# A decoder layer: rounding q and k by TensorE, the values' bias moved behind the attention, and one cross attention pair earlier

**Profiler page.** How to read it: one execution, slowest core, us unless ns; L and a number is a source line. 1 busy time by engine, 2 the same in 40 slices (tenths; PEclk the granted TensorE clock), 3 DMA queues, 4 the chain that set the end, 5 groups by cost and what they waited for, 6 DMA issues and landing times.

```text
span 252.8 us, 6548 instructions
## 1 busy us (share of the span) xinstructions
PE 222.9 (88%) x2314; PEld 106.5 (42%) x2314; DVE 214.7 (85%) x436; ACT 181.4 (72%) x274; POOL 160.1 (63%) x347
## 2 busy tenths in 40 slices
PE   5886787899999999989999979999999789888864
PEld 2443425334354544444444533344534233445453
DVE  5599999899999999979989986578896995479994
ACT  4320373755757887778869976988688979999881
POOL 8369988368633595657846767842996852354760
PEclk9999999999999999999999997999999959999999
DMA  5898359338191542603513210452217100000102
GB/s 146 249 304 177 93 192 226 133 73 194 65 177 37 129 96 88 131 0 100 92 65 95 76 27 3 130 135 60 66 52 186 20 5 3 2 23 0 42 25 84
DMA packets 29120, 24.01 MB, mean 95 GB/s; under 512 B 3488, under 2 KB 28704, under 8 KB 29088
## 3 DMA queue, kind: packets, MB, share of 16 engines
q1 hardware_dynamic: 27712, 22.48, 35.2%
q10 hardware_dynamic: 1376, 1.12, 1.4%
HBM read 12.36 MB, written 10.96 MB: 92 GB/s over the span
## 4 chain that ended last, share of the span: by engine, by line
PE 43%; DVE 14%; ACT 10%; DMA 9%; issue 8%; POOL 8%; SPq 6%; DVEq 0%; POOLq 0%; ACTq 0%
PE oacc L995 12%; PE slot L974 7%; ACT prob L791 6%; DMA kst<-scratch 6%; PE slot L944 5%; DVE nmax L1211 3%; DMA qst<-mrows 3%; PE slot_single L1017 3%; PE oacc L853 2%; PE slot L1052 2%; SPq L411 2%; PE slot_single L880 2%; SPq L526 2%; SPq L538 2%; PE slot_single L1004 1%
## 5 line engine op out<-in xcount | busy, mean ns | idle before, releaser
L791 ACT ACTIVATE prob<-slot 128x1024 f32<-128x1024 f32 (+1 forms) x112 | 111.2, 1021 | 29.6 <-PE slot L974 28.8
L1211 DVE TENSOR_REDUCE nmax<-slot 128x2 f32<-128x768 f32 (+1 forms) x96 | 78.2, 862 | 4.9 <-PE slot L953 4.3
L995 PE MATMUL oacc<-prob,vst 128*32 128x512 f32 (+3 forms) x640 | 64.1, 486 | 1.5 <-POOL prob L671 0.9
L671 POOL TENSOR_SCALAR_AFFINE_SELECT prob<-prob 128x512 f32<-128x512 f32 (+1 forms) x80 | 44.0, 558 | 26.3 <-ACT prob L791 25.0
L944 PE MATMUL slot<-kst,qst 48*128 48x512 bf16 (+3 forms) x256 | 30.9, 300 | 4.8 <-DVE nmax L1211 1.7
L974 PE MATMUL slot<-qst,kst 50*128 50x512 bf16 (+3 forms) x256 | 29.8, 303 | 2.6 <-ACT prob L791 1.2
L1204 DVE TENSOR_REDUCE nmax<-slot 128x8 f32<-128x616 f32 x32 | 24.8, 794 | 7.0 <-PE slot L944 6.3
L953 PE MATMUL slot<-maskb,shiftb 64*128 64x128 bf16 (+2 forms) x320 | 23.8, 226 | 0.0
L995 PEld LDWEIGHTS oacc<-prob,vst 128*32 128x32 f32 x640 | 14.2, 109 | 17.1 <-issue 9.6
L1207 DVE TENSOR_REDUCE nmax<-slot 128x4 f32<-128x1024 f32 x16 | 19.5, 1218 | 0.7 <-PE slot L953 0.7
L944 PEld LDWEIGHTS slot<-kst,qst 48*128 48x128 bf16 x256 | 9.5, 94 | 24.8 <-ACT prob L791 9.2
...
## 6 DMA issues: line engine op xcount, KB each, us to landing
...
qst<-mrows SPq DMA_DIRECT2D x64, 4.0 KB
...
```

What stands on the lines that cost most here:

```text
L671: nc.gpsimd.affine_select(out=blocks, in_=blocks, compare_op=ALU.is_ge, fill=0.0, base=0, pattern=pattern, channel_multiplier=-1).then_inc ...
L791: nc.scalar.activation(prob[u % 2][0:rows, c, :], slots[SLOT[slot]][0:rows, :, :].rearrange("p e t -> p (e t)"), ACT.Exp).then_inc(slot_re ...
L995: mm = nc.tensor.matmul(oacc[32 * c:32 * c + 32, kt * P:T], vst[u % NV][:, kt, c, :], prob[u % 2][:, n, col:col + T - kt * P], start=(h == ...
L1211: last = nc.vector.tensor_reduce(nm[:, :, j, i], s[:, :, col:col + keys], AX.X, ALU.max, negate=True)
```

**Timings so far.**

- median of 3 runs: 255.73 us
- the profiled execution: 254.49 us, span 252.8 us
- TensorE busy: 222.9 us, 88%
- VectorE busy: 214.7 us, 85%
- ScalarE busy: 181.4 us, 72%
- GpSimd busy: 160.1 us, 63%
- chain that ended last: TensorE 43%, VectorE 14%, ScalarE 10%, DMA 9%, issue 8%, GpSimd 8%

**Task.**

```python
x = x + _L0_attn_ref(_layernorm(x, axis=-1), L0_attn_qkv_w, L0_attn_qkv_b, L0_attn_proj_w, L0_attn_proj_b)
x = x + _L0_xattn_ref(_layernorm(x, axis=-1), ctx_1024, ctx_1024, L0_xattn_Wq, L0_xattn_bq, L0_xattn_Wk, L0_xattn_bk, L0_xattn_Wv, L0_xattn_bv, L0_xattn_Wo, L0_xattn_bo)
x = x + _L0_ffn_ref(_layernorm(x, axis=-1), L0_ffn_w1, L0_ffn_b1, L0_ffn_w2, L0_ffn_b2)
...
# self attention, causal; the cross attention is the same without the mask, keys and values from the context
attn = jnp.einsum('bhqd,bhkd->bhqk', q, k) / scale
attn = jnp.where(causal, attn, -jnp.inf)
attn = jax.nn.softmax(attn, axis=-1)
out = jnp.einsum('bhqk,bhkd->bhqd', attn, v)
return out.transpose(0, 2, 1, 3).reshape(Bn, Tn, Cn) @ proj_w + proj_b
...
# feed forward: rmsnorm, rounding of the rows to 8 bits and of the weights to -1, 0, 1, gelu between two products
```

**Change tried.**

- `("cross", 0, 0)` stands between `("self", 3, 0)` and `("self", 3, 1)`.
- For q and k of batches 1 to 3 in the self attention, TensorE adds the product of a rounded part with the negated identity into the bank that holds q or k (`qn`, `kn`), and ScalarE copies the next part from that bank, with the bias. The bank is given back after the third part. VectorE's `qr` and `kr` and GpSimd's `q1`, `q2`, `k1`, `k2` of these batches are gone; batch 0 and the cross attention keep theirs.
- The copies of the values out of PSUM (`vc`, `cvb`) go from VectorE to ScalarE without the bias; the bias is a column that is added to the turned attention (`attnT`).
- In the last batch of the feed forward two of the four sums of squares are taken by VectorE (`fsd`) instead of ScalarE.
- The lists of all engines are ordered anew, and the matmuls on zeros are 16 instead of 22.

```diff
-         ("self", 3, 0), ("self", 3, 1), ("cross", 0, 0), ("cross", 0, 1), ("cross", 1, 0), ("cross", 1, 1),
+         ("self", 3, 0), ("cross", 0, 0), ("self", 3, 1), ("cross", 0, 1), ("cross", 1, 0), ("cross", 1, 1),
...
+PEELED = (("q", 1), ("q", 2), ("q", 3), ("k", 1), ("k", 2), ("k", 3),)
...
 PE_FILL = """
-    turn.1.3 mturn.4.1 score.28.0.1 mturn.28.1 fup.1.0.1 oturn.14.1 fhturn.1.1.4 bturn.3.1 fhturn.2.0.7
-    fhturn.3.0.1 fdown.3.1.1
+    wmean.1 fturn.1.1 fturn.3.4 bturn.3.1 fup.3.0.1 fhturn.2.0.2 fhturn.2.1.4 fdown.2.1.1 fdown.3.1.1
 """
...
 # PE_ORDER, the start
-    turn.0.3 k.0.3 q.0.0 v.0.1 ksel.2 ksum qsel.0 qsum cv.3 score.0.0.1 wmean.2 score.0.1.0 score.0.2.2 turn.1.3
-    score.0.3.1 score.0.4.0 score.1.0.2 q.1.3 k.1.1 mturn.0.3 score.1.1.0 score.1.2.2 v.1.3 score.1.3.1 turn.2.0
+    turn.0.3 k.0.3 q.0.0 v.0.1 ksel.2 ksum qsel.0 qsum ck.3 score.0.0.1 wmean.2 cv.0 score.0.1.1 score.0.2.2
+    score.0.3.0 turn.1.3 score.0.4.1 q.1.3 k.1.2 score.1.0.0 qn.1.0 kn.1.0 score.1.1.1 qn.1.1 mturn.0.0 kn.1.1
...
+neg = sb("neg", [P, P], BF16)
+sqv = sb("sqv", [P, 2, FEAT])
+nc.scalar.activation(neg[:, :], identb[:, :], ACT.Copy, scale=-1.0).then_inc(neg_made, 1)
...
 # write_part
+            if part < 2:
+                eng.wait_ge((part0, part1)[part][n], splits_of(n, job))
+            elif ("qk"[n], job) in PEELED:
+                slot_used(eng, ("qk"[n], job))
+            else:
+                eng.wait_ge(split[n], rests_of(n, job))
...
+        def rests_of(n, job):
+            return sum((n == 0 or kind == "self") and ("qk"[n], m) not in PEELED for m, (kind, _) in enumerate(JOBS[:job + 1]))
...
 # ScalarE
+                elif what in ("q1", "q2", "k1", "k2") and (what[0], event[1]) in PEELED:
+                    n, job, part = int(what[0] == "k"), event[1], int(what[1])
+                    cross = int(JOBS[job][0] == "cross")
+                    bias = bqk_sb[:, 1:2] if n else bq_scaled[:, cross:cross + 1]
+                    act_e.wait_ge(peeled[n], PEELS[n][what[0] + "n", job, part - 1] + 1)
+                    nc.scalar.activation(parts[n][:, part, :], bank((what[0], job))[:, :], ACT.Identity, bias=bias)\
+                        .then_inc((part1[n], read((what[0], job)))[part - 1], 1)
+                elif what == "vc":
...
+                    nc.scalar.activation(vcomp[:, b % 2, :, :, 0:D], bank(("v", job))[:, :].rearrange("p (i h d) -> p i h d", i=NT, d=D),
+                                         ACT.Copy).then_inc(read(("v", job)), 1)
...
-                    turned_attention(act_e, lambda to, of: nc.scalar.activation(to, of, ACT.Copy), event[1])
+                    turned_attention(act_e, lambda to, of, by: nc.scalar.activation(to, of, ACT.Identity, bias=by), event[1])
...
-                    for i in range(2 * p, 2 * p + 2):
+                    for i in range(2 * p, 2 * p + (1 if b == B - 1 else 2)):
                         nc.scalar.activation(sq[:, i, :], act[:, b % 2, i, :], ACT.Square, accum_out=ssum[:, b % 2, i:i + 1])\
                             .then_inc(f_sq, 1)
...
 # TensorE
+                elif what in ("qn", "kn"):
+                    _, job, part = event
+                    n = int(what == "kn")
+                    pe.wait_ge(neg_made, 1)
+                    pe.wait_ge((part0, part1)[part][n], splits_of(n, job))
+                    nc.tensor.matmul(bank((what[0], job))[:, :], neg[:, :], parts[n][:, part, :], start=False, stop=True,
+                                     skip_group_check=True).then_inc(peeled[n], 1)
...
 # VectorE
-                elif what == "vc":
...
-                    nc.vector.tensor_tensor(
-                        vcomp[:, b % 2, :, :, 0:D], bank(("v", job))[:, :].rearrange("p (i h d) -> p i h d", i=NT, d=D),
-                        bv_bc[:, :].rearrange("p (h d) -> p h d", d=D).unsqueeze(1).to_broadcast([P, NT, H, D]), ALU.add)\
-                        .then_inc(read(("v", job)), 1)
...
-                    turned_attention(dve, nc.vector.tensor_copy, event[1])
+                    turned_attention(dve, lambda to, of, by: nc.vector.tensor_scalar(to, of, by, None, ALU.add), event[1])
...
+                elif what == "fsd":
+                    _, b, p = event
+                    t = 2 * p + 1
+                    dve.wait_ge(f_pow, 2 * b - 2)
+                    slot_used(dve, ("fup", b, p))
+                    nc.vector.scalar_tensor_tensor(out=sqv[:, p, :], in0=act[:, b % 2, t, :], scalar=1.0, in1=act[:, b % 2, t, :],
+                                                   op0=ALU.mult, op1=ALU.mult, accum_out=ssum[:, b % 2, t:t + 1]).then_inc(f_sqv, 1)
```

More of the change, by code:

```diff
@@ L81 @@
[L81 to L120, removed]
@@ L121 @@
-    fhturn.1.1.1 fdown.1.0.2 fturn.3.0 bturn.3.3 fup.3.0.0 fup.3.1.2 fdown.1.1.3 fhturn.2.0.1 fhturn.2.1.0
-    fdown.2.0.3 fdown.2.1.2 fhturn.3.0.1 fhturn.3.1.0 fdown.3.0.3 fdown.3.1.2
+    turn.0.3 k.0.3 q.0.0 v.0.1 ksel.2 ksum qsel.0 qsum ck.3 score.0.0.1 wmean.2 cv.0 score.0.1.1 score.0.2.2
+    score.0.3.0 turn.1.3 score.0.4.1 q.1.3 k.1.2 score.1.0.0 qn.1.0 kn.1.0 score.1.1.1 qn.1.1 mturn.0.0 kn.1.1
+    v.1.0 turn.2.3 score.1.2.1 q.2.3 score.1.3.0 score.1.4.2 qn.2.0 prob.0.0.1 qn.2.1 score.2.0.0 prob.0.1.1
@@ new lines @@
+    score.2.1.2 k.2.3 score.2.2.1 score.2.3.0 prob.0.2.2 kn.2.0 value.0.0 prob.0.3.1 v.2.2 mturn.1.0 prob.0.4.1
+    kn.2.1 turn.3.0 score.2.4.2 value.0.1 score.3.0.0 q.3.3 score.3.1.1 prob.1.0.2 value.0.2 score.3.2.0 qn.3.0
+    score.3.3.2 prob.1.1.1 qn.3.1 value.0.3 score.3.4.0 prob.1.2.1 mturn.2.3 score.4.0.2 k.3.3 score.4.1.0
+    prob.1.3.1 score.4.2.2 kn.3.0 value.1.0 score.4.3.1 kn.3.1 prob.1.4.0 score.4.4.2 value.1.1 score.5.0.1
+    prob.2.0.0 mturn.3.3 value.1.2 score.5.1.2 prob.2.1.0 mturn.4.3 value.1.3 score.5.2.1 prob.2.2.0 score.5.3.2
@@ new lines @@
+    value.2.0 prob.2.3.1 score.5.4.0 oturn.0.3 prob.2.4.2 score.6.0.1 prob.3.0.0 value.2.1 prob.3.1.2
+    score.6.1.1 value.2.2 prob.3.2.0 score.6.2.2 prob.3.3.1 value.2.3 score.6.3.0 mturn.5.3 score.6.4.2
+    prob.3.4.1 value.3.0 score.7.0.0 score.7.1.1 prob.4.0.2 value.3.1 mturn.6.3 prob.4.1.0 score.7.2.2 value.3.2
+    prob.4.2.1 score.7.3.0 value.3.3 prob.4.3.2 score.7.4.1 v.3.3 score.8.0.0 prob.4.4.2 score.8.1.1 oturn.1.3
+    mturn.7.0 prob.5.0.2 value.4.0 prob.5.1.0 score.8.2.2 aturn.0.3 prob.5.2.1 score.8.3.0 value.4.1 score.8.4.2
@@ new lines @@
+    prob.5.3.1 prob.5.4.0 oproj.0.3 value.4.2 value.4.3 prob.6.0.1 prob.6.1.2 score.9.0.0 value.5.0 score.9.1.1
+    score.9.2.0 prob.6.2.2 value.5.1 mturn.8.3 prob.6.3.1 score.9.3.2 value.5.2 value.5.3 score.9.4.0
+    score.10.0.1 prob.6.4.2 value.6.0 prob.7.0.0 score.10.1.2 turn.4.3 prob.7.1.1 score.10.2.0 value.6.1
+    score.10.3.2 prob.7.2.1 oturn.2.3 prob.7.3.0 value.6.2 score.10.4.1 prob.7.4.2 score.11.0.0 q.4.3 mturn.9.1
+    value.6.3 score.11.1.2 prob.8.0.0 prob.8.1.1 value.7.0 score.11.2.2 score.11.3.0 value.7.1 value.7.2
@@ new lines @@
+    value.7.3 score.11.4.1 mturn.10.3 prob.8.2.2 score.12.0.0 oturn.3.3 prob.8.3.1 prob.8.4.2 value.8.0
+    score.12.1.0 prob.9.0.1 aturn.1.3 score.12.2.2 prob.9.1.0 score.12.3.1 value.8.1 mturn.11.3 prob.9.2.2
+    score.12.4.0 value.8.2 prob.9.3.1 score.13.0.2 oproj.1.3 prob.9.4.0 score.13.1.1 prob.10.0.2 value.8.3
+    mturn.12.3 value.9.0 prob.10.1.0 score.13.2.2 value.9.1 prob.10.2.1 score.13.3.0 value.9.2 prob.10.3.2
+    score.13.4.1 value.9.3 turn.5.3 score.14.0.0 prob.10.4.2 score.14.1.1 mturn.13.3 oturn.4.0 prob.11.0.2
@@ new lines @@
+    score.15.0.1 q.5.3 prob.11.1.0 score.15.1.2 prob.11.2.1 value.10.0 prob.11.3.0 prob.11.4.2 value.10.1
+    value.10.2 value.10.3 prob.12.0.1 value.11.0 mturn.14.3 prob.12.1.0 prob.12.2.2 value.11.1 value.11.2
+    value.11.3 prob.12.3.1 mturn.15.3 prob.12.4.0 score.16.0.2 oturn.5.3 value.12.0 score.16.1.1 prob.13.0.2
+    prob.13.1.0 aturn.2.3 value.12.1 score.16.2.1 score.16.3.2 prob.13.2.0 value.12.2 value.12.3 prob.13.3.1
+    score.16.4.0 value.13.0 prob.13.4.2 score.17.0.1 oproj.2.3 mturn.16.0 score.17.1.2 prob.14.0.1 score.17.2.0
@@ new lines @@
+    value.13.1 value.13.2 value.13.3 prob.14.1.1 prob.15.0.2 score.17.3.0 oturn.6.3 prob.15.1.1 value.14.0
+    prob.16.0.2 score.17.4.0 prob.16.1.1 value.15.0 score.18.0.2 prob.16.2.0 score.18.1.1 turn.6.3 mturn.17.2
+    score.19.0.0 prob.16.3.2 score.19.1.1 q.6.3 mturn.18.0 score.20.0.2 prob.16.4.1 value.16.0 prob.17.0.0
+    score.20.1.2 value.16.1 mturn.19.3 score.21.0.1 prob.17.1.2 score.21.1.0 value.16.2 prob.17.2.1 value.16.3
+    prob.17.3.2 prob.17.4.0 oturn.7.3 mturn.20.1 value.17.0 prob.18.0.2 prob.18.1.1 value.17.1 value.17.2
@@ new lines @@
+    value.17.3 score.22.0.0 prob.19.0.2 prob.19.1.1 value.18.0 score.22.1.0 oturn.8.3 mturn.21.2 value.19.0
+    score.23.0.1 mturn.22.3 aturn.3.0 score.23.1.2 prob.20.0.1 oproj.3.3 mturn.23.0 prob.20.1.2 score.24.0.1
+    prob.21.0.0 oturn.9.3 prob.21.1.2 score.24.1.1 value.20.0 prob.22.0.0 score.25.0.1 score.25.1.2 aturn.4.3
```

(73 more changed lines are left out.)

125 lines of the change are left out of this document (45 added, 80 removed).

**Predicted.** VectorE was taken to bound 24 to 60 us, with TensorE just as full from 60 to 100. Start 2.5 us, cross pair 1.5 us and tail half a microsecond sum to 4.5 us less: 251.2 us, range 246.5 to 255.0.

**After the run.** The edit saved 2.9% of the run time.

The kernel after takes 249.84 us (median of 6 runs, 246.93 to 251.26) against 257.33 us of the kernel before on the same chip (median of 6 runs, 254.41 to 258.94). The ratio is 0.971, with a 95% interval of 0.965 to 0.977: 7.4 us less, 5.9 to 8.9. The profiled executions lie closer together, 250.46 against 254.49 us, spans 248.5 and 252.8.

A forecast was written before the change was run, and what follows sets the result against it.

The forecast's parts named there:

- within 2%: Whole kernel: outcome within 2% of the kernel before, chance 0.48; faster by over 2% 0.42, slower by over 2% 0.10.
- VectorE sets the pace of the start: 24 to 60 us: VectorE is the limit; some 6 us off it there give 2.5 us with earlier first scores.
- The strongest way to the other side: At twelve peels TensorE waits for ScalarE's copies while q and k keep banks: 8 us more, 259 us.
- The peels' price on TensorE, 3 us really added: 24 to 60 us: twelve added matmuls take 4.5 us on TensorE, about 3 us counted as really added.
- From 60 to 100 us, nothing would be won: 60 to 100 us: TensorE is full, 38.13 of 40 us, so relieving only VectorE pays nothing there.
- The cross pair between two self pairs, 1.5 us: Turn from self to cross attention: long matmuls fill TensorE's wait, busy 4.60 of 6 us, and save 1.5 us.
- The two squares in the tail, half a microsecond: Tail: two squares moved from ScalarE to VectorE save half a microsecond.
- GpSimd's relief: 24 to 60 us: GpSimd loses its rounding there too; no size or chance of its own was given.

**Why the prediction was right, and where it was not.**

**The main cause.** The gain of 2.9% arises while the self attention starts up and runs in, and it is time in which TensorE no longer waits. The peels (twelve matmuls by which TensorE itself takes a rounded part off q or k in its bank) and the copies of the values by ScalarE, together with lists of all engines ordered for them, keep it supplied. When the sixth of the sixteen attention pairs is copied out, at 130.53 instead of 135.30 us, TensorE has been busy for 121.1 us in both kernels, at a granted clock of 1.00, and idle for 9.4 instead of 14.2 us. The lead of the profiled execution is 0.4 us when the first pair is copied out, 3.5 us at the fourth and 4.8 us at the sixth, before any of the other orders behind it. With the new lists and moves up to about there and the old order behind, the ratio to the kernel before was 0.984 (0.977 to 0.991), with a lead of 3.2 us at the fourth pair; between the fourth and the fifth, where the lists were joined, it lost 1.3 us of it. How the gain divides between the moves and the order of the lists is not shown.

**The end time and the sum: near, and partly by luck.** 251.2 us was predicted, within 246.5 to 255.0, and 249.84 us measured. The gain was taken too small: 4.5 us of 255.73, with "within 2%" as the likelier outcome, against 7.4 us of 257.33 by the ratio (5.9 to 8.9). Between the profiled executions the 4.5 us seem to fit, but by terms that cancel. The start was to give 2.5 us, the cross pair 1.5, the tail 0.5; the lead was 4.8 us at the sixth pair, shrank to 3.6 at the sixteenth and was 4.3 at the end.

**VectorE sets the pace of the start, and its relief pays there: right in place, too small, and incomplete as a cause.** 2.5 us were expected, and 4.8 us of lead came. Eleven idle operations, 8.1 us, put back on VectorE in the kernel after raised the ratio from 0.971 to 0.991 (0.977 to 1.004), lost before the first pair was copied out; a fall of TensorE's clock in that stretch, to 0.85 and 0.93 for 8 us each, may hold up to 1.8 of the 5.4 us lost there, an estimate from these shares. But VectorE's time alone bought nothing: the values' copies moved to ScalarE by themselves, 3.4 us off VectorE in lists otherwise kept, gave 1.002 (0.995 to 1.010). What the step left out is the order. Each engine works off one fixed list, and in these runs time that came free on one engine was of use only with lists in which the others bring it work earlier.

**The strongest way to the other side was real, and the new lists avoided it.** It said that TensorE would stand at the peels for ScalarE's copies, up to 8 us, while q and k keep their banks. With the peels alone, set into the old lists, that happened: TensorE waited 4.6 us at them in all, 2.96 us of it at one, and the kernel took 266.98 us, 1.051 of the kernel before; the first pair was copied out 11.4 us later, so that more than these waits was lost. In the kernel after TensorE is idle for 1.6 us in all ahead of the twelve peels. The reverse also holds: with the peels undone in the new lists the ratio was 1.034, where the first load of maxima stood behind writes of q that spread over 5.6 us; with the values' copies back on VectorE 1.026; there VectorE stood 2.1 us at one copy, with the maxima behind it. The Trainium skill, on the page "PSUM — Partial Sum Buffer", section "Engine vs sequencer instructions", states that the queues of ScalarE, VectorE and GpSimd are strictly first in, first out. The trace agrees: that copy started at 19.75 us, the first of the maxima behind it at 20.36.

**The peels' price on TensorE, 3 us really added: not seen in the end time.** Their records last 4.6 us, as taken (12 at 383 to 386 ns). But in the first 58 us, where they all are, TensorE's busy time rises by 3.4 us (46.77 to 50.16) while its idle time falls by as much, and the work is ahead: they fitted into time in which TensorE had been idle. What the start would have gained without them was not measured.

**From 60 to 100 us, nothing would be won: wrong.** The prediction read TensorE's 38.13 busy us of 40 as full. After, it has 39.17 in the same stretch, and between the copying out of the first pair (58 us) and the fourth (107 us) 3.2 us of lead were added. About 1.1 us is idle time that was still there: from 58 to 107 us TensorE is busy for 48.15 instead of 47.04 us. The rest is work that the start had already done ahead, 418 against 387 matmuls by 58 us, so that this gain, made before 58 us, shows only behind it.

**The cross pair between two self pairs, 1.5 us: this step failed.** The weak spot it was to fill is gone: from 148 to 154 us TensorE has 5.90 of 6 us at a granted clock of 1.00, where it had 4.60 at 0.79. Yet when the same nine pairs were done, the lead had gone from 4.8 us, at the sixth, to 4.2. The kernel after has a new hole later, in its windows:

```profile
192.00:196.00 4.00, 0.71 (x19) 0.41 (x18) 1.24 (x3) 3.19 (x4) 3.33 (x6) 1.00 0.78 169
196.00:200.00 4.00, 4.00 (x24) 0.83 (x28) 3.49 (x12) 2.48 (x6) 2.09 (x10) 0.58 0.01 2
```

TensorE is busy for 0.71 of 4 us, and then runs mostly at the lower of its two clock levels. From the sixth pair's copy to the end, the kernel after takes 118.0 us, the kernel before 117.5. Over all profiled executions it was 116.6 to 119.7 us with the new order behind the sixth pair (six of them) and 116.5 to 119.6 with the old (five). So the 1.5 us are not seen: filling one weak spot did not shorten the way to the end. What TensorE waited for in the new hole is not shown, and no run moved the pair alone.

**The two squares in the tail, half a microsecond: not told apart.** From the last pair's copy to the end it takes 28.1 instead of 28.7 us, but no run changed the squares alone.

**What stays open.** How much of the gain belongs to the peels, how much to the values and how much to the order can't be read from these runs, since a part set alone into the old lists saved nothing (1.002) or cost time (1.051), and a part taken out of the new lists brought stalls of its own. Whether a new order without any move would have gained was not tried. 10.4 us of load put on GpSimd in the kernel after gave 0.986 (0.974 to 0.997), which overlaps with 0.971 (0.965 to 0.977); by the middles that is half of the gain, so that GpSimd's relief remains a rival to VectorE's, possible and not shown. Both loads came with a lower clock of TensorE in the profiled start.
